# Expert rows scattered back to token order, and the first phase in three streams per graph

### Which function is being tuned?

```python
x = x + gat(layernorm(x), adj)           # attention over the graph
x = x + mamba(layernorm(x))              # all 16 graphs: 8192 nodes
x = x + gcn(layernorm(x), adj)
x = x + top1_experts(layernorm(x))       # 32 small experts, one per node
x = x + gru_gnn(layernorm(x))
x = x + attention_and_top2(layernorm(x)) # attn, then 8 experts, 2 per node
x = x + root_gnn(layernorm(x), adj)      # L3_gnn: adj @ h
x = x + top2_of_16(layernorm(x))         # 16 experts, 2 per node, own norm

# a layer with two experts per node
ti, tp = top_k(router(x), 2)
out = sum_k tp[k] * expert[ti[k]](x)
```

### What does the change do?

Each row sent to an expert grows by one word, 129 instead of 128, that holds the place (choice and node) to which the result goes. The experts phases scatter their rows by that word from GpSimd into `moe_back`, which is in token order, instead of storing them from ScalarE's queue; rows past the end carry a place out of bounds and are dropped. Second and last phase load two contiguous blocks per graph. The table of gather rows `row_of` and its correction in the table phase go; the zero tails are written from SyncE's queue, and the weights of the first experts are loaded in the table phase rather than at the start. In the first phase, each graph becomes three streams (first normalization; the layers; second norm, router and scatter), the scatter of a graph goes out in its own stream, x and xh have four buffers instead of two, and the plans of all phases are new.

```diff
-        moe_in = nc.dram_tensor("moe_in", (E3 * REGION + 2 * T * U * P, P), F32, kind="Internal").ap()
-        moe_out = nc.dram_tensor("moe_out", (P * TILES(E3), P), F32, kind="Internal").ap()
+        ROW, PLACES = P + 1, 2 * B * N
+        moe_in = nc.dram_tensor("moe_in", (E3 * REGION + P, ROW), F32, kind="Internal").ap()
+        moe_back = nc.dram_tensor("moe_back", (PLACES, P), F32, kind="Internal").ap()
...
+        x4 = [x[0][:], x[1][:], tok(experts[:, 0:N]), tok(experts[:, N:2 * N])]
+        xh4 = [xh[0][:], xh[1][:], tok(experts[:, 2 * N:3 * N]), tok(experts[:, 3 * N:4 * N])]
...
-            load(e2_w1[:], d["e2_w1_t"]); load(e2_w3[:], d["e2_w3_t"])
-            for f in range(FCH):
-                load(e2_w2[0:FW[f], :, f, :], d["e2_w2_t"][P * f:P * f + FW[f]])
...
+        def pre_vector(dve, ch, g):
+            u = g % U
+            yield
+            dve.wait_ge(S[f"x_in{g % 4}"], 16 * (g // 4 + 1))
+            if g >= U:
+                dve.wait_ge(S[f"normed{u}"], of_lane(g - U, NORMS, "attn"))
+            stats_vector(dve, ch, "gat", g)
+            yield
+            if g >= 4:
+                dve.wait_ge(S["e2_base"], at(g - 4))
+            apply_vector(dve, "gat", g)
...
+        def addressed(ch, rows, g, k):
+            ch.link(nc.gpsimd.iota(rows[:, :, P:ROW].bitcast(I32), [[P, T], [1, 1]], base=k * B * N + g * N, channel_multiplier=1))
+
+        def scatter_steps(pool, ch, g):
+            u = g % U
             for k in range(2):
...
+                for half in range(2):
+                    yield
+                    pool.wait_ge(S["route_rows"], at(g))
+                    if half == 0:
+                        if k > 0 or g >= U:
+                            pool.wait_ge(S[f"scattered{u}"], 16 * T * (2 * (g // U) + k))
+                        addressed(ch, sent[u], g, k)
+                    for t in range(2 * half, 2 * half + 2):
+                        scatter_tile(sent[u], sent_to[u], k, t, S[f"scattered{u}"])
...
-        def gathered_gpsimd(pool, b, n, g, t):
+        def returned(sp, b, g):
             for k in range(2):
-                nc.gpsimd.indirect_dma_start(
-                    out=b.got[k][:, cols(t)], out_offset=None, in_=moe_out[0:P * TILES(n)],
-                    in_offset=bass.IndirectOffsetOnAxis(ap=row_of[:, T * g + t, k:k + 1], axis=0))\
-                    .then_inc(S[f"gathered{g % LANES}"], 16)
+                sp.dma_start(tok(b.got[k]), moe_back[k * B * N + N * g:k * B * N + N * (g + 1), :]
+                             .rearrange("(t p) c -> p t c", p=P)).then_inc(S[f"gathered{g % LANES}"], 16)
...
-                            act.dma_start(moe_out[P * j:P * (j + 1), :], rows_out_at(j)).then_inc(S[f"out_written{j % RING}"], 16)
+                @block.gpsimd
+                def _(pool):
+                    for j in range(jobs):
+                        pool.wait_ge(S[f"rows_in{j % RING}"], 16 * (j // RING + 1))
+                        pool.wait_ge(S["t_out_sb"], j + 1)
+                        nc.gpsimd.indirect_dma_start(
+                            out=moe_back, out_offset=bass.IndirectOffsetOnAxis(ap=rows_in_at(j)[:, P:ROW].bitcast(I32), axis=0),
+                            in_=rows_out_at(j), in_offset=None, bounds_check=PLACES - 1, oob_is_err=False)\
+                            .then_inc(S[f"out_written{j % RING}"], 16)
...
-        APART = 1570
+        APART = 1751
...
-            lanes = [lane(name, engine, ch, u) for u in range(U)]
-            for steps in lanes:
-                next(steps)
-            for _, g, _ in sorted((g * APART + start, g, k) for g in range(B) for k, start in enumerate(START[name])):
-                next(lanes[g % U], None)
+            running = [[chain.from_iterable(steps) for steps in streams(name, engine, ch, g)] for g in range(B)]
+            for graph_streams in running:
+                for steps in graph_streams:
+                    next(steps, None)
+            for _, g, s, _ in sorted((g * APART + start, g, s, k) for g in range(B) for s, plan in enumerate(START[name])
+                                     for k, start in enumerate(plan)):
+                next(running[g][s], None)
...
-        SECOND_APART = 311
+        SECOND_APART = 175
...
-        LAST_APART = 99
+        LAST_APART = 79
```

More of the change, by code:

```diff
@@ L227, in build_network @@
         rows = per("rows", [P, T, 2], I32)
-        sent = per("sent", [P, T, P])
+        sent = per("sent", [P, T, ROW])
         sent_to = per("sent_to", [P, T, 2], I32)
@@ L910, in mamba_gpsimd @@
             pool.wait_ge(S[f"normed{u}"], of_lane(g, NORMS, "mamba"))
[L911 to L916, removed]
+            nc.gpsimd.tensor_tensor(x4[g % 4], x4[g % 4], m_blin[:].unsqueeze(1).to_broadcast([P, T, P]), ALU.add)
             yield
@@ L947, in gcn_tensor @@
             for t in range(T):
-                mm = nc.tensor.matmul(PS[u][:, 0, :], xh[u][:, t, :], adjT[u][:, t, :], start=(t == 0), stop=(t == T - 1))
+                mm = nc.tensor.matmul(PS[u][:, 0, :], xh4[g % 4][:, t, :], adjT[u][:, t, :], start=(t == 0), stop=(t == T - 1))
             mm.then_inc(S["gcn_sum"], 1)
@@ L1272, in route_place, with scatter_tile @@
             ch.link(nc.vector.tensor_reduce(idxf[u][:, :, 1], oh2[u][:, :, 0:n], AX.X, ALU.add))
-            nc.vector.tensor_copy(sent_to[u][:], idxf[u][:])
-            nc.vector.tensor_copy(row_of[:, tiles, :], idxf[u][:]).then_inc(S["route_rows"], 1)
-        def scatter_tile(pool, u, t):
-            for k in range(2):
-                nc.gpsimd.indirect_dma_start(
[L1279 to L1285, removed]
+            nc.vector.tensor_copy(sent_to[u][:], idxf[u][:]).then_inc(S["route_rows"], 1)
+        def addressed(ch, rows, g, k):
+            ch.link(nc.gpsimd.iota(rows[:, :, P:ROW].bitcast(I32), [[P, T], [1, 1]], base=k * B * N + g * N, channel_multiplier=1))
+        def scatter_tile(rows, to, k, t, landed):
+            nc.gpsimd.indirect_dma_start(
+                out=moe_in, out_offset=bass.IndirectOffsetOnAxis(ap=to[:, t, k:k + 1], axis=0),
+                in_=rows[:, t, :], in_offset=None).then_inc(landed, 16)
+        def scatter_steps(pool, ch, g):
+            u = g % U
+            for k in range(2):
+                for half in range(2):
+                    yield
+                    pool.wait_ge(S["route_rows"], at(g))
[5 more added lines that the diff above has]
+                        scatter_tile(sent[u], sent_to[u], k, t, S[f"scattered{u}"])
         PAIRS = range(NHA // 2)
@@ L1369, in attn_tensor @@
             route_ranks(pe, E2, u, at(g))
[L1371 to L1375, removed]
         def attn_scalar(act, g):
@@ L1507, in attn_gpsimd, with tail_gpsimd @@
                         .then_inc(S["a_shares"], 1)
+        def tail_gpsimd(pool, ch, g):
+            u = g % U
+            yield
+            pool.wait_ge(S["t_mean_sq"], at(g))
+            nc.gpsimd.tensor_tensor(sm[u][:, 7, 8:12], sm[u][:, 7, 4:8], minus_half[:], ALU.pow).then_inc(S["t_rms"], 1)
             yield
             pool.wait_ge(S["a_x"], at(g))
-            nc.gpsimd.tensor_tensor(x[u][:], x[u][:], xh[u][:], ALU.add).then_inc(S["e2_base"], 1)
-            yield
-            mean_square_rms(pool, u, at(g, 1, 2))
+            nc.gpsimd.tensor_tensor(x4[g % 4], x4[g % 4], xh4[g % 4], ALU.add).then_inc(S["e2_base"], 1)
+            yield from scatter_steps(pool, ch, g)
         LANES = 4
         def lane_buffers(lane):
-            u, first = lane % U, 7 * (lane // U)
+            u, first = lane % U, (7 * N + T) * (lane // U)
+            flat = work[u][:].rearrange("p s n -> p (s n)")
             own = experts[:, 6144 + 512 * lane:6144 + 512 * (lane + 1)]
@@ L1528, in wide @@
             def wide(k):
-                return work[u][:, first + k, :]
+                return flat[:, first + N * k:first + N * (k + 1)]
             b = Lane()
@@ L1731, in second_gpsimd @@
             nc.gpsimd.tensor_tensor(b.rstd[:, 0, :], b.var[:, 0, :], minus_half[:], ALU.pow).then_inc(S["e3_rstd"], 1)
-            for t in range(T):
-                yield
-                pool.wait_ge(S["route_rows"], g + 1)
-                for k in range(2):
-                    nc.gpsimd.indirect_dma_start(
-                        out=moe_in, out_offset=bass.IndirectOffsetOnAxis(ap=b.sent_to[:, t, k:k + 1], axis=0),
-                        in_=b.sent[:, t, :], in_offset=None).then_inc(S[f"scattered{g % LANES}"], 16)
+            landed = S[f"scattered{g % LANES}"]
+            for k in range(2):
+                for half in range(2):
+                    yield
+                    pool.wait_ge(S["route_rows"], g + 1)
+                    if half == 0:
+                        if k > 0 or g >= LANES:
+                            pool.wait_ge(landed, 16 * T * (2 * (g // LANES) + k))
+                        addressed(ch, b.sent, g, k)
+                    for t in range(2 * half, 2 * half + 2):
+                        scatter_tile(b.sent, b.sent_to, k, t, landed)
```

(86 more changed lines are left out.)

252 lines of the change are left out of this document (113 added, 139 removed), and 33 rows, old and new, of the table START.

### Where does the old version spend its time?

How to read it: one execution, slowest core, us unless ns; L and a number is a source line. 1 busy time by engine, 2 the same in 40 slices (tenths; PEclk the granted TensorE clock), 3 DMA queues, 4 the chain that set the end, 5 groups by cost and what they waited for, 6 DMA issues and landing times. The chain is left out here.

```text
span 3887.8 us, 48640 instructions
## 1 busy us (share of the span) xinstructions
PE 2833.5 (73%) x15862; PEld 1955.2 (50%) x15862; DVE 2018.9 (52%) x6141; ACT 1302.3 (33%) x3394; POOL 1219.0 (31%) x1242
## 2 busy tenths in 40 slices
PE   2678888887888888888888888846998455549900
PEld 1456555555555565555555655534775233337600
DVE  3355555555555555555555555333444555544455
ACT  1244343343443343433434433312443111125500
POOL 3122332332322323323223223112000687730077
PEclk9689888898898898888988988968999666669955
DMA  4000000010000000100000000002112444233243
GB/s 131 1 22 18 19 31 17 17 33 6 28 30 10 27 17 17 33 17 17 33 6 28 28 11 17 3 8 62 54 55 62 134 123 122 62 111 84 64 126 91
DMA packets 201218, 172.49 MB, mean 44 GB/s; under 512 B 24225, under 2 KB 166252, under 8 KB 200332
## 3 DMA queue, kind: packets, MB, share of 16 engines
q1 hardware_dynamic: 143437, 115.73, 9.7%
q0 software_dynamic: 17216, 35.29, 3.0%
q10 hardware_dynamic: 40320, 18.37, 1.7%
HBM read 115.70 MB, written 53.61 MB: 44 GB/s over the span
## 5 line engine op out<-in xcount | busy, mean ns | idle before, releaser
L1572 POOL DMA_INDIRECT work<-moe_out,row_of x256 | 257.5, 1006 | 669.4 <-issue 427.0
L487 POOL TENSOR_TENSOR rstd<-var,minus_half 128x4 f32<-128x4 f32 x96 | 110.3, 1149 | 576.2 <-DVE var L465 576.2
L1937 PE MATMUL PS<-experts,work 128*128 x832 | 275.0, 439 | 0.4 <-ACT work L2060 0.2
L1396 ACT ACTIVATE work<-PS,sm 128x128 f32<-128x128 f32 (+3 forms) x256 | 131.4, 525 | 274.2 <-DVE sm L1451 274.2
L1342 PE MATMUL PS<-work 128*128 128x128 f32 x1280 | 187.0, 305 | 41.3 <-POOL work L1505 41.0
L1342 PEld LDWEIGHTS PS<-work 128*128 128x128 f32 x1280 | 178.1, 219 | 70.6 <-POOL work L1505 67.3
L1955 PE MATMUL PS<-experts,work 128*128 (+1 forms) x1392 | 210.9, 282 | 0.1
L1505 POOL TENSOR_TENSOR work<-ident,sm 128x256 f32<-128x256 f32 x128 | 78.4, 612 | 397.2 <-DVE sm L1457 394.5
L1955 PEld LDWEIGHTS PS<-experts,work 128*128 128x128 f32 (+1 forms) x1392 | 177.2, 191 | 3.9 <-issue 0.9
L2016 DVE SCALAR_TENSOR_TENSOR work<-work,PS 128x341 f32<-128x341 f32 x136 | 69.6, 512 | 170.8 <-ACT work L2008 170.8
L1930 PE MATMUL PS<-ident,work 128*128 128x128 f32 x280 | 78.8, 282 | 106.5 <-DMA work<-moe_in 104.6
(11 more groups left out here) (448 smaller groups left out, 7369.5 us busy)
## 6 DMA issues: line engine op xcount, KB each, us to landing
adjT<-in_adj_t_dram SPq DMA_DIRECT2D x24, 1024.0 KB, 5.3
work<-moe_in SPq DMA_DIRECT2D x280, 64.0 KB, 1.8
moe_out<-work ACTq DMA_DIRECT2D x280, 64.0 KB, 1.5
adjT<-in_adj_dram SPq DMA_DIRECT2D x16, 1024.0 KB, 5.2
experts<-in_adj_t_dram SPq DMA_DIRECT2D x8, 1024.0 KB, 5.3
carry_x<-x SPq DMA_DIRECT2D x24, 256.0 KB, 2.3
x<-in_x_dram SPq DMA_DIRECT2D x16, 256.0 KB, 2.8
work<-moe_out,row_of POOLq DMA_INDIRECT x256, 2.7
```

The source lines that it names most:

```text
L487: nc.gpsimd.tensor_tensor(rstd[u][:], var[u][:], minus_half[:], ALU.pow).then_inc(S[f"rstd{u}"], 1)
L1396: ins = nc.scalar.activation(work[u][:, 7 + h, 0:w], PS[u][:, h, 0:w], ACT.Exp, scale=HDA ** -0.5, bias=sm[u][:, 1 + t, h:h + 1], accum_ou ...
L1572: nc.gpsimd.indirect_dma_start(out=b.got[k][:, cols(t)], out_offset=None, in_=moe_out[0:P * TILES(n)], in_offset=bass.IndirectOffsetOnAxis ...
L1937: mm = nc.tensor.matmul(PS[j % 2][:, 1 + b, 0:hidden], work[j % 2][:, 3, cols((j // 2) % 2)], w(expert[j]), start=True, stop=True)
```

### How fast was the old version?

| what | value |
|---|---|
| time, median of 3 | 3889.8 us |
| the profiled execution, its time and its span | 3889.67 us, 3887.8 us |
| TensorE busy | 2833.5 us (73%) |
| VectorE busy | 2018.9 us (52%) |
| ScalarE busy | 1302.3 us (33%) |
| GpSimd busy | 1219.0 us (31%) |
| granted TensorE clock, mean | 0.834 |
| indirect gathers on GpSimd (256) | 257.5 us busy, 1006 ns each |
| DMA, over the span | 172.49 MB, 44 GB/s |

### Faster or slower?

Run time went down by 7.5%.

The changed kernel takes 3599.87 us (3598.92 to 3601.61, 4 runs) against 3892.39 us (3889.19 to 3895.28, 4 runs) for the kernel before, a ratio of 0.9249 with a 95% interval of 0.9233 to 0.9265. The profiled execution after took 3600.03 us, its span is 3598.2 us.

What follows compares the result with a forecast made beforehand. The prediction took five successive stretches, each with its own limit, GpSimd's indirect transfers pacing the second phase. Savings of 85 + 50 + 20 + 15 + 120 = 290 us gave 3600 us, between 3440 and 3750.

Steps and rivals of the forecast that it cites:

- GpSimd sets the pace of the second phase; without eight gathers it takes 18.5 us a graph, 85 us less.: Second phase: two plain loads replace eight gathers, GpSimd falls from 23.8 to some 14.5 us; 18.5 us a graph taken.
- The last phase falls by 50 us, to 9 us a graph.: Last phase: without its eight gathers, a graph goes from 12.3 to 9 us, over 6.9 us of VectorE; 50 us less.
- In the first phase a third of TensorE's gaps close, 120 us.: First phase: normalization and routing tail overlap as own streams, closing a third of 423 us of TensorE gaps; least certain term.
- The experts phases stay as they are, the scatter hides on GpSimd.: Experts phases: the output scatter, about 1.3 us a tile on idle GpSimd, hides under the tile's 2.5 us.
- The start is 20 us shorter, the two tables 15 us.: Start: 4.2 MB less weights, about 20 us; tables: weights return, scatters, gather table and half the idle go, 15 us less.
- The strongest way to the other side: the new order holds TensorE up, 4120 us.: First phase rival: 25 us more per graph, 400 us, against 170 us gained elsewhere; slower was given 0.08.

### Why was the prediction right, and where it was not?

The predicted time, 3600 us, is the measured one, but its parts erred in both directions and cancelled, and the granted clock of the first phase helped.

The main cause of the outcome is the shortening of the second and the last phase, 168.6 of 289.6 us, and in the second phase it needed two things at once. Four kernels fetch the rows by gathers or by plain loads, in the order of steps of before or in the new one, all else being the change. Their two phases took:

| | second phase, us | last phase, us |
|---|---|---|
| gathers, order of before | 424.0 | 198.2 |
| plain loads, order of before | 413.7 | 135.8 |
| gathers, new order | 409.9 | 197.5 |
| plain loads, new order (the change) | 326.8 | 119.8 |

- **GpSimd sets the pace of the second phase; without eight gathers it takes 18.5 us a graph, 85 us less.** The size held (92.5 us; 16.9 us from one graph's step to the next), but the path was only half the truth. GpSimd was one of two limits of nearly the same length. The other was an order in which VectorE, which works in order, stood through each graph's product with the adjacency matrix on TensorE, about 7.2 us a graph, 115 us in the kernel before. Removing the gathers alone gave about 10 us, changing the order alone 14 us, both together 97 us. The prediction read GpSimd's full timeline and stopped there. The wait for TensorE was in the same trace, on an engine busy only 52% of the phase. In the changed kernel, the addition of that product alone was planned early again, at 291 instead of 407: the kernel took 3710.00 us and its second phase 390.5 instead of 326.8 us, 64 of the 87 us that the new order is worth once the gathers are gone.
- **The last phase falls by 50 us, to 9 us a graph.** The mechanism was right, the size too small: 76.1 us. Here the gathers were the one limit, worth 62 us even in the old order; the new order gave another 16 us. VectorE is now busy for 106 of 119.8 us, so the phase came down to 7.5 us a graph, close to the 6.9 us of VectorE's work that the prediction had named.
- **In the first phase a third of TensorE's gaps close, 120 us.** Mis-sized by half: 58.3 us, of which 51 us are gaps (495 to 444 us) and 7 us busy time. With the first phase put back into its old order the kernel took 3670.24 us, and its first phase had 508 us of gaps at equal busy time, so the order is the cause. It closed TensorE's wait in the graph attention, from 101 to 5 us, and opened others of 23 us each in the later attention and the recurrent layer. About a tenth of the gaps went, not a third. And the 58.3 us stand at a favourable clock: four other kernels with the same order in this phase had 443 us of gaps too, but were busy for 2096 to 2112 instead of 2063 us, and their first phase took 2539 to 2555 us, only 10 to 26 us under the kernel before.
- **The experts phases stay as they are, the scatter hides on GpSimd.** The scatter hides: the first experts phase takes 324.7 us with it and 324.0 with a plain store from GpSimd. But the step failed in the first experts phase, which lost 21.3 us. In the kernel before, ScalarE's queue held the plain store, with its wait for the result of an earlier tile, ahead of the copy that starts the next one: 0.90 us of waiting and 0.33 us of issue in a tile of 2.46 us. With that store alone moved to GpSimd's queue the kernel before took 3860.88 us, its first experts phase 324.0 instead of 346.0 us.
- **The start is 20 us shorter, the two tables 15 us.** 13.2 us at the start, 18.8 and 9.2 in the tables, 41.2 together: the start was taken too high, the tables too low. Before, GpSimd issued the last graphs' sixteen scatters in the first table stretch (2614.9 to 2635.0 us) and then eight of zero rows behind the experts' last rows, and sixteen such in the second; now the former go out at the end of the first phase and SyncE writes the zero rows.
- **The strongest way to the other side: the new order holds TensorE up, 4120 us.** It did not: TensorE's gaps in the first phase fell from 495 to 444 us.

The terms erred by 62 us too much in the first phase and by 26, 21, 8 and 6 us too little in the last phase, the first experts, the second phase, and start and tables. That is 61 us, so the sum agreed by cancellation. It is luck also in that the first phase of the changed kernel ran at the better clock; at the busy time of the four others the kernel would have taken an estimated 33 to 48 us more.

On what a transfer's slice on GpSimd covers, the Trainium skill's page "Perfetto Trace Analysis", section "DMA Instruction — SWDGE (GPSIMD)", says that the slice of such a transfer ends when its last descriptor is written, not when the data has moved. The trace agrees: a scatter of the changed experts phases shows 0.98 us on GpSimd and lands 2.3 us (median) after its issue.

What limits the second phase now is partly the change's own: the word that names a row's place is in the row, and the second copy of a row may get its new word only when the first four transfers have landed. The trace shows this wait of GpSimd 16 times, 61.0 us in total. VectorE waits up to 5.8 us for the arithmetic that stands behind it, 44.9 us in total. No run takes this wait away, so what that would give is not shown.

### What carries over to other kernels?

A full engine is a limit, but not the only one that may be of that length: before pricing its relief, look in the same stretch for another engine's regular wait of the same period, and ask what the phase would take if the full engine were gone. Where engines run in order, the distance in the plan between sending work to another engine and taking its result can decide a phase (64 us here, by the place of one addition), and a transfer that waits in a compute engine's queue holds up the compute behind it. When runs differ in a phase that was not edited, compare idle time and busy time by phase before reading a total.

### What did the runs show of the hardware?

The same order of instructions, with the same 443 us of TensorE idle time, gave a first phase of 2507 to 2555 us, 1.9% apart, in TensorE's busy time. In the steady part, 1085 to 1385 us, the kernel after had a granted clock of 0.87 and then 0.91 in two stretches of 150 us; the run with one number changed in the second phase had 0.87 and 0.86 there. In such stretches the kernel after goes on alternating between 0.91 and 0.87 from 335 to 2285 us; the kernel with plain loads and the order of before in its later phases does so up to 935 us and then stays at 0.86 and 0.87. Four runs of that one kernel took 3735 to 3754 us, at a mean granted clock of 0.837 in the shortest and 0.831 to 0.834 in the others. The clock reads 0.50 in the phases without TensorE work, that is 1.2 GHz, and 0.97 to 0.98 of 2.4 GHz in the experts phases, where TensorE is busy for 95% of the time. Why one run had the lower clock for less of the first phase than another is open: what is known to differ between them is the start of the phase, within 1 us, an index table that two of them write ahead of it, and code that runs later.

Moving a plain store from ScalarE's queue to GpSimd's was worth 22 us in a phase of 346 us, 0.20 us in each tile of 2.46 us. In ScalarE's queue the store had stood 0.90 us in its wait for VectorE's result and 0.33 us in its issue, ahead of the next tile's copy. Initiating transfers from several engines saves, by the Trainium skill's page "DMA: Bandwidth & Descriptors", section "Issuing engines are not separate DMA queues", only the time on the sequencer that it takes to initiate them, which is usually small relative to the transfer. The 0.20 us a tile are within the 0.33 us of the issue, so the size does not speak against it; how much of it was the wait and how much the issue, no run separates.
